# Score tiles of 8 heads by 16 positions, computed in the row halves of the TensorE array

## The edit

A tile now has 16 positions by 8 heads: the lower 64 rows of the array hold heads 0 to 7, the upper 64 heads 8 to 15, and each row half has its own matmul into a bank of its own. The positions of a group are finished in two phases of 16. The mask comes from a small bfloat16 product of hot and tri, and the bias from q_pos and toep in plain float32 for all groups, as matmuls of 64 rows by 64 columns of the array. The split of q_pos (pos_high on ScalarE, pos_low on VectorE) is gone, and so is the zeroing of future probabilities on GpSimd. All scores of group gg + 1 come ahead of the transposes of group gg, and with three or four chunks two of the transposes come ahead of the products with v, the rest behind them. Each load of q_pos and of toep becomes two.

```diff
-        toep_parts, toep_mask = sb("toep_parts", [P, BAND], F32R), sb("toep_mask", [P, BAND], F32R)
+        hot, tri = sb("hot", [P, P], BF16), sb("tri", [P, GI], BF16)
...
-        q_heads = [sb(f"q_heads{k}", [P, GI * H]) for k in range(2)]
-        q_split = [[sb(f"q_split_{name}{k}", [P, GI * H], F32R) for k in range(2)] for name in ("high", "low")]
-        q_pos = sb("q_pos", [P, 2, P // QI, QI * H])
-        pos_high = [sb(f"pos_high{k}", [P, GI * H], F32R) for k in range(2)]
-        pos_low = [sb(f"pos_low{k}", [P, GI * H], F32R) for k in range(2)]
+        q_heads = [sb(f"q_heads{k}", [P, GI * OCT]) for k in range(2)]
+        q_split = [[sb(f"q_split_{name}{k}", [P, GI * OCT], F32R) for k in range(2)] for name in ("high", "low")]
+        q_pos = sb("q_pos", [P, 2, P // QI, QI * OCT])
...
-                eng.dma_start(q_pos[rows:rows + HD, c % 2, :, H * i:H * (i + 1)], spread[i]).then_inc(ld_qpos[b * T + c], 16)
+                for half in range(2):
+                    rows = ROWS * half + HD * (QI - 1 - i)
+                    eng.dma_start(q_pos[rows:rows + HD, c % 2, :, OCT * i:OCT * (i + 1)],
+                                  spread[i][:, :, OCT * half:OCT * (half + 1)]).then_inc(ld_qpos[b * T + c], 16)
...
-            sp.dma_start(toep[0:ROWS, :],
-                         bass.AP(rel_scratch, 0, [[1, QI], [REL_COLS, HD], [1, BAND]])).then_inc(ld_toep, 16)
+            for half in range(2):
+                sp.dma_start(toep[ROWS * half:ROWS * (half + 1), :],
+                             bass.AP(rel_scratch, 0, [[1, QI], [REL_COLS, HD], [1, BAND]])).then_inc(ld_toep, 16)
...
+            pool.memset(hot[:], 0.0).then_inc(g_const, 1)
+            for half in range(2):
+                masked(hot[ROWS * half:ROWS * (half + 1)].rearrange("p (i h) -> p i h", h=OCT), 0, 1, [[-1, 2 * QI], [0, OCT]],
+                       ALU.not_equal, 1.0, 8 + half)
+            pool.wait_ge(g_const, 10)
+            pool.memset(tri[:], 0.0).then_inc(g_const, 1)
+            for half in range(2):
+                masked(tri[ROWS * half:ROWS * (half + 1)], 0, 1, [[-1, GI]], ALU.is_ge, NEG, 11 + half)
...
-                    pool.tensor_tensor(out[:].rearrange("p (i h) -> p i h", h=H), cols.unsqueeze(2).broadcast_to([P, GI, H]),
-                                       head_mask[:].unsqueeze(1).broadcast_to([P, GI, H]),
+                    pool.tensor_tensor(out[:].rearrange("p (i h) -> p i h", h=OCT), cols.unsqueeze(2).broadcast_to([P, GI, OCT]),
+                                       oct_mask[:].unsqueeze(1).broadcast_to([P, GI, OCT]),
                                        ALU.mult).then_inc(g_build, 2 // len(parts))
 
-            def future_zero(gg):
-
-                if gg >= 2:
-                    pool.wait_ge(pe_tra, (gg - 1) // G * NTR + TR0[(gg - 1) % G])
-                first = GI * (gg % G) + QI
-                pool.memset(prob_a[gg % 2][:, 0:GT - 1, first:first + GI - QI], 0.0).then_inc(g_zero, 1)
-
             def normalise_a(gg, t):
 
-                pool.wait_ge(v_rca, GT * gg + t + 1)
-                row = prob_a[gg % 2][:, t, 0:GI * (gg % G) + QI * (t + 1)]
+                pool.wait_ge(v_rca, 2 * gg + t // 2 + 1)
+                row = prob_a[gg % 2][:, t, 0:GI * (gg % G + 1)]
...
-                if gg == 0:
-                    pool.wait_ge(g_build, 2)
-                    pool.tensor_copy(toep_mask[ROWS:P], toep[ROWS:P]).then_inc(g_toep, 1)
-                    for k in range(2):
-                        pool.tensor_copy(pos_low[k][ROWS:P].rearrange("p (t n) -> p t n", t=GT), q_pos[ROWS:P, 0, 0:GT, :]).then_inc(g_toep, 1)
-                    pool.wait_ge(g_toep, 3)
...
-            def pos_halves(gg):
-                k, n = gg % 2, LARGE.index(gg)
-                act.wait_ge(ld_qpos[gg // T], 16 * QI)
-                act.wait_ge(pe_sa, GT * (gg - 1))
-                tiles = q_pos[0:ROWS, gg // T % 2, GT * (gg % T):GT * (gg % T + 1), :]
-                for half in range(2):
-                    copy(pos_high[k][half * ROWS:(half + 1) * ROWS].rearrange("p (t n) -> p t n", t=GT), tiles, a_pos)
...
             def exp_a(gg, t):
                 act.wait_ge(v_maxa, GT * gg + t + 1)
-                if t == 0:
-                    act.wait_ge(g_zero, gg + 1)
-                n = GI * (gg % G) + QI * (t + 1)
+                if t == 0 and gg >= 2:
+                    act.wait_ge(pe_tra, (gg - 1) // G * NTR + TR0[(gg - 1) % G])
+                n = GI * (gg % G + 1)
...
-            def scores_a(gg, t):
+            def scores_a(gg):
                 k, b, g = gg % 2, gg // G, gg % G
-                if t == 0:
-                    pe.wait_ge(g_build, 2 * (gg + 1))
-                    if gg in LARGE:
-                        pe.wait_ge(a_pos, 2 * (LARGE.index(gg) + 1))
-                        pe.wait_ge(v_pos, LARGE.index(gg) + 1)
-                    else:
-                        pe.wait_ge(ld_qpos[gg // T], 16 * QI)
-                    if g == 0:
-                        pe.wait_ge(v_prep, b * V_PREP + 2)
-                    if g == FULL:
-                        pe.wait_ge(g_half, 2 * b + 2)
-                        pe.wait_ge(g_toep, 3)
-                        pe.wait_ge(a_toep, 2)
-                        pe.wait_ge(v_toep, 1)
+                n = GI * (g + 1)
+                near = [max(0, GI * g + QI * (s + 1) - BAND) for s in range(GT)]
+                pe.wait_ge(g_build, 2 * (gg + 1))
+                if g == 0:
+                    pe.wait_ge(v_prep, b * V_PREP + 2)
+                if g == FULL:
+                    pe.wait_ge(g_half, 2 * b + 2)
+                if gg == 0:
+                    pe.wait_ge(g_const, 13)
+                if g < FULL:
+                    passes = ((q_heads[k], kT[b]), )
+                else:
+                    passes = [(q_split[q][k], keys[b]) for q, keys in ((0, kT_high), (0, kT_low), (1, kT_high))]
+                for ph in range(2):
+                    if gg > 0:
+                        pe.wait_ge(a_expa, GT * (gg - 1) + 2 * ph + 2)
+                    for m, (q, keys) in enumerate(passes):
+                        for half in range(2):
+                            rows = slice(ROWS * half, ROWS * (half + 1))
+                            pe.matmul(bank[:, 2 * ph + half, 0:n], q[rows, P * ph:P * (ph + 1)], keys[rows, 0:n],
+                                      start=(m == 0), stop=False, skip_group_check=True)
+                    for half in range(2):
+                        rows = slice(ROWS * half, ROWS * (half + 1))
+                        pe.matmul(bank[:, 2 * ph + half, GI * g + 2 * QI * ph:n], hot[rows, :], tri[rows, 0:GI - 2 * QI * ph],
+                                  start=False, stop=False, skip_group_check=True)
+                    if ph == 0:
+                        pe.wait_ge(ld_qpos[gg // T], 2 * 16 * QI)
                     if gg == 0:
-                        pe.wait_ge(ld_toep, 16)
-                        pe.wait_ge(g_const, 11)
-                if gg > 0:
-                    pe.wait_ge(a_expa, GT * (gg - 1) + t + 1)
-                n = GI * g + QI * (t + 1)
-                near = max(0, n - BAND)
-                rows = slice(P * t, P * (t + 1))
-                band = slice(BAND - n + near, BAND)
-                if g < FULL:
-                    if near:
-                        pe.matmul(bank[:, t, 0:near], q_heads[k][:, rows], kT[b][:, 0:near], start=True, stop=True)
-                    pe.matmul(bank[:, t, near:n], q_heads[k][:, rows], kT[b][:, near:n], start=True, stop=False)
-                    pe.matmul(bank[:, t, near:n], q_pos[:, gg // T % 2, GT * (gg % T) + t, :], toep[:, band],
-                              start=False, stop=True).then_inc(pe_sa, 1)
-                    return
-                for m, (q, keys) in enumerate(((0, kT_high), (0, kT_low), (1, kT_high))):
-                    pe.matmul(bank[:, t, 0:n], q_split[q][k][:, rows], keys[b][:, 0:n], start=(m == 0), stop=False,
-                              skip_group_check=True)
-                pe.matmul(bank[:, t, near:n], pos_high[k][:, rows], toep_parts[:, band], start=False, stop=False,
-                          skip_group_check=True)
-                pe.matmul(bank[:, t, near:n], pos_low[k][:, rows], toep_mask[:, band], start=False, stop=True,
-                          skip_group_check=True).then_inc(pe_sa, 1)
+                        pe.wait_ge(ld_toep, 2 * 16)
+                    for s in range(2):
+                        tile = 2 * ph + s
+                        end = GI * g + QI * (tile + 1)
+                        for half in range(2):
+                            rows = slice(ROWS * half, ROWS * (half + 1))
+                            last = pe.matmul(bank[ROWS * s:ROWS * (s + 1), 2 * ph + half, near[tile]:end],
+                                             q_pos[rows, gg // T % 2, GT * (gg % T) + tile, :],
+                                             toep[rows, BAND - end + near[tile]:BAND], start=False, stop=True,
```

(147 more changed lines are left out.)

## The program it belongs to

```python
scores = jnp.einsum('bhid,bhjd->bhij', q, k)
rel = jnp.einsum('bhid,pd->bhip', q, rel_key)
rel_idx = jnp.clip(j - i + p - 1, 0, p - 1)          # p = 256
bias = jnp.take_along_axis(rel, rel_idx, axis=3)
logits = jnp.where(j <= i, (scores + bias) * scale, -jnp.inf)
attn = jax.nn.softmax(logits, axis=-1)
out = jnp.einsum('bhij,bhjd->bhid', attn, v)
```

## The kernel as it stood

| | |
|---|---|
| median of 3 runs | 544.59 us (539.04 to 544.82) |
| profiled execution, its own time | 545.54 us |
| its span | 543.7 us |
| mean granted TensorE clock | 0.947 |
| TensorE busy, whole span | 489.9 us (90%) |
| VectorE, ScalarE, GpSimd busy | 401.8, 303.1, 222.6 us |
| TensorE, VectorE, ScalarE, GpSimd busy from 50 to 120 us | 63.15, 52.85, 48.01, 52.84 us, clock 1.00 |
| the same from 120 to 150 us | 25.36, 18.38, 15.70, 21.09 us, clock 0.83 |
| the same from 150 to 212 us | 54.08, 48.08, 41.47, 40.82 us, clock 0.97 |

### Its profile

The page is one execution under the profiler, slowest core; times in us unless marked ns, Lnnn a source line. Parts: engine busy times, 40 slices in busy tenths (PEclk is TensorE's granted clock), DMA queues, the critical chain, the costliest instruction groups (busy, mean ns, idle before and its releaser), DMA issues.

```text
span 543.7 us, 13144 instructions
## 1 busy us (share of the span) xinstructions
PE 489.9 (90%) x4639; PEld 406.0 (75%) x4639; DVE 401.8 (74%) x1159; ACT 303.1 (56%) x823; POOL 222.6 (41%) x346
## 2 busy tenths in 40 slices
PE   6799989897988887879999999999999999999892
PEld 3677878776776776668888888888788888888440
DVE  3426888653897776698888889884888889874466
ACT  2336777652767664246657656652566666664152
POOL 8546988636888653131222231221222211211044
PEclk9659999996989999889999999999999999999887
DMA  3400100000020000000000000000000000000001
GB/s 83 105 2 7 25 1 7 2 6 0 7 46 1 1 21 1 2 21 1 21 19 19 21 17 7 21 21 7 15 22 21 19 10 11 1 2 2 1 0 39
DMA packets 25440, 8.62 MB, mean 16 GB/s; under 512 B 11034, under 2 KB 25388, under 8 KB 25388
## 3 DMA queue, kind: packets, MB, share of 16 engines
q1 hardware_dynamic: 24044, 7.63, 5.6%
q10 hardware_dynamic: 1344, 0.30, 0.3%
HBM read 6.87 MB, written 1.06 MB: 15 GB/s over the span
## 4 chain that ended last, share of the span: by engine, by line
PE 56%; DVE 24%; ACT 9%; issue 6%; POOL 2%; DMA 1%; ACTq 0%; DVEq 0%; POOLq 0%
PE bank L685 11%; PE bank L878 9%; PE bank L985 8%; ACT prob_b L561 5%; DVE stat_a L1151 4%; DVE stat_b L1226 4%; PE bank L771 3%; PE bank L808 3%; DVE pos_low L1163 3%; PE bank L863 2%; PE bank L766 2%; PE bank L1078 2%; PE bank L767 2%; ACT prob_a L545 2%; PE bank L982 2%
## 5 line engine op out<-in xcount | busy, mean ns | idle before, releaser
L561 ACT ACTIVATE prob_b<-bank,stat_b 128x544 f32<-128x544 f32 x128 | 91.4, 714 | 106.5 <-DVE stat_b L1226 102.9
L407 POOL TENSOR_SCALAR prob_b<-prob_b,stat_b 128x544 f32<-128x544 f32 x64 | 46.0, 718 | 186.3 <-DVE stat_b L1232 186.3
L545 ACT ACTIVATE prob_a<-bank,stat_a 128x8 f32<-128x8 f32 (+42 forms) x128 | 60.6, 476 | 68.3 <-DVE stat_a L1151 67.6
L1226 DVE TENSOR_REDUCE stat_b<-bank 128x1 f32<-128x544 f32 x128 | 86.7, 719 | 13.3 <-PE bank L878 11.7
L394 POOL TENSOR_SCALAR prob_a<-prob_a,stat_a 128x8 f32<-128x8 f32 (+42 forms) x128 | 60.9, 484 | 56.4 <-DVE stat_a L1156 56.2
L1151 DVE TENSOR_REDUCE stat_a<-bank 128x1 f32<-128x8 f32 (+42 forms) x128 | 52.0, 418 | 34.6 <-PE bank L767 25.8
L685 PE MATMUL bank<-ident,prob_b 128*128 128x128 f32 (+1 forms) x576 | 76.5, 279 | 0.0
L985 PE MATMUL bank<-probT_a,v_pair 128*64 128x128 f32 x1024 | 70.4, 280 | 0.0
L685 PEld LDWEIGHTS bank<-ident,prob_b 128*128 128x128 f32 (+1 forms) x576 | 60.9, 139 | 9.7 <-issue 1.8
L685 PE MATMUL bank<-ident,prob_a 128*128 128x128 f32 (+3 forms) x320 | 49.0, 283 | 13.3 <-ACT outT_b L495 7.2
L985 PEld LDWEIGHTS bank<-probT_a,v_pair 128*64 128x64 f32 x1024 | 55.0, 137 | 7.8 <-issue 0.2
(11 more groups left out here) (190 smaller groups left out, 1075.4 us busy)
## 6 DMA issues: line engine op xcount, KB each, us to landing
w_pair<-in_L_xattn_Wkv SPq DMA_DIRECT2D x32, 64.0 KB, 2.0
w_pair<-in_L_xattn_Wq SPq DMA_DIRECT2D x16, 64.0 KB, 1.9
w_pair<-in_L_xattn_Wm SPq DMA_DIRECT2D x16, 64.0 KB, 2.0
q_pos<-q_scratch SPq DMA_DIRECT2D x60, 8.0 KB
q_scratch<-outT_b SPq DMA_DIRECT2D x2, 256.0 KB, 2.3
xwo_sb<-in_L_xattn_Wo SPq DMA_DIRECT2D x1, 512.0 KB
we_sb<-in_L_ffn_W SPq DMA_DIRECT2D x1, 512.0 KB
out_x<-prob_a SPq DMA_DIRECT2D x2, 256.0 KB, 2.3
```

The lines of the kernel that those rows point to most:

```text
L407: pool.tensor_scalar(row, row, stat_b[:, 2, 0:1], 1.0, ALU.mult, ALU.mult).then_inc(g_nb, 1)
L545: act.activation(prob_a[gg % 2][:, t, 0:n], bank[:, t, 0:n], ACT.Exp, bias=stat_a[:, 0, gg % 2, t:t + 1], scale=1.0, accum_out=stat_a[:, 1 ...
L561: act.activation(prob_b[i][:, h, :].rearrange("p (c n) -> p c n", c=2), bank[:, 2 * h:2 * h + 2, 0:KH], ACT.Exp, bias=stat_b[:, 0, h:h + 1 ...
L1226: dve.tensor_reduce(stat_b[:, 0, h:h + 1], bank[:, 2 * h:2 * h + 2, 0:KH], AX.XY, ALU.max, negate=True).then_inc(v_maxb, 1)
```

## Expected

The prediction took TensorE as nearest to its limit in the self-attention, with waits running through the split of q_pos. It summed 544.6 - 22 (large groups) - 4 (small groups) + 1.5 (start) to about 520 us; predicted 521, 80% between 507 and 538.

## Measured

The edit saved 3.1% of the run time.

The changed kernel takes 527.07 us (median of 4 runs, 522.19 to 527.37), the kernel before 543.77 us on the same chip (539.04 to 544.82): a ratio of 0.9689, 95% interval 0.962 to 0.9757. The profiled execution took 527.1 us, its span is 525.4 us, 18.3 us under the 543.7 us of before.

What follows compares the result with a forecast made beforehand.

Steps and rivals of the forecast that it cites:

- The row halves run together and halve the key passes: Self-attention scores: matmuls on the two row halves overlap, halving key-pass time, about 1.1 us less TensorE per large group.
- Position and mask cost what the split products did, plus 0.15 us: Scores of large groups: float32 bias in four overlapping quadrants costs about the two split products, the mask about 0.15 us.
- The rest of TensorE's work was put at no change: Large groups: beyond key passes, bias and mask no TensorE change was listed; 0.9 us less work per group.
- A large group takes 7.0 us, 6.3 of them work: Kernel before, 50 to 120 us: ten large groups take 7.0 us each, 6.3 us TensorE work, the rest waiting.
- The split of q_pos on the path: Large groups: the split, with VectorE's pos_low ahead of the maxima, leaves the chain of waits, saving some tenths of a us.
- The new order: Self-attention: all scores ahead of the transposes, named only in the slow case, where TensorE becomes the only limit.
- Twenty large groups, minus 22 us: Self-attention: twenty large groups become 1.1 us shorter each, 0.9 from TensorE's work, some tenths from the split; minus 22 us.
- Twelve small groups, minus 4 us: Self-attention: the twelve small groups, partly at the lower clock, give some 4 us.
- The start, plus 1.5 us: Kernel start: position loads double, and four more on the path cost about 1.5 us.
- The way to the other side: Large groups: quadrants don't overlap, float32 matmuls cost 3.6 us for 1.0, time near 560 us; slower by over 1%: 0.07.

## Looking back

### Why the prediction was right, and where its sum was off

The kernel was forecast at 521 us within 507 to 538, faster, and took 527.07 us beside 543.77. The direction and the range held; the largest term was too big, because position and mask cost more than it allowed for and the second batch row kept its waits.

The main cause of the measured gain is TensorE: it had less work, and it waited less. In the self-attention it is the engine nearest to its limit (busy for 56.7 of 63.2 us in the kernel before). The change shortens its work (with the key passes doubled the kernel took 0.9979 of the time before, no clear gain), takes a conversion on ScalarE and VectorE out of the chain that feeds it (put back, it cost 6.4 us), and leaves it hardly any other wait. The ten large groups of the first batch row show it with the clock at 1.00 throughout:

| kernel | length us | TensorE busy us | idle us |
|---|---|---|---|
| before | 63.2 | 56.7 | 6.5 |
| before, without the split of q_pos | 60.5 | 56.6 | 3.9 |
| changed | 54.4 | 53.3 | 1.1 |
| changed, split put back | 57.5 | 53.7 | 3.8 |
| changed, key passes doubled | 63.6 | 63.4 | 0.2 |
| changed, two transposes between the phases of scores | 61.5 | 53.7 | 7.8 |

So of 8.8 us, 3.4 are less work of TensorE, about 2.7 (3.1 seen from the other side) the split of q_pos that is gone, and about 2.7, the remainder, are other waits that went. The last share is a difference, not an experiment of its own. Two things may have made it, and no run separates them: the new order, and the lighter work of the engines around TensorE. Without the split the kernel before still had GpSimd busy for 46.6 us of these groups and VectorE for 41.0; in the changed kernel they are busy for 35.8 and 36.9 us.

That the forecast came as near as it did is in part luck: per large group of the first row it had 0.9 us of work and some 0.2 of waiting, and 0.34 us of work and 0.54 of waiting went. About half of that waiting, 0.27 us, stood in no term of the sum.

- **The row halves run together and halve the key passes.** Predicted was 1.1 us less per large group. Added up from the timelines, from each start to the next, the key passes of the ten groups took 21.6 us before and 12.1 us after, 0.95 us less per group. With the passes doubled again they took 22.4 us, the ten groups 9.2 us more, and the kernel a ratio of 0.9979 to the kernel before: the step held, and without it no gain is left that the interval (0.9932 to 1.0026) would show. The trace agrees with what the Trainium skill, page "TensorEngine Tiling (Array Packing)", section "Tiling Modes", says, that different tiles of the array load weights and multiply in parallel.
- **Position and mask cost what the split products did, plus 0.15 us.** This is the term that was mis-sized. By the same adding up, position and mask took 0.96 us per large group before and 1.44 us now (1.2 us of float32 products, 0.24 us of mask): 0.48 us more and not 0.15. The four quadrants do run together: their eight records, 402 ns long on average, all lie within 0.68 us. Even so they cost more than the two split products, and the columns are what costs: with 64 in place of 264 TensorE's work in the ten groups fell from 53.3 to 47.0 us.
- **The rest of TensorE's work was put at no change.** It took about 0.12 us more per group, above all the transposes (15.2 us in the ten groups, 14.5 before). So TensorE's work fell by 0.34 us per large group where 0.9 was forecast.
- **A large group takes 7.0 us, 6.3 of them work.** This was read from a window of 70 us that holds the ten groups and 6.8 us besides, small groups above all. The ten groups take 63.2 us, 6.3 each, with 5.7 us of work. The forecast gain doesn't rest on it, only the slow outcome below.
- **The split of q_pos on the path.** Predicted as some tenths per large group. Taken alone out of the kernel before, it gave 5.8 us (538.6 us), 0.3 us per group; put back into the changed kernel, as work that nobody reads, it cost 6.4 us (535.04 us). The forecast read it rightly from the chain of waits, which ran through VectorE's subtraction, and it is a third of the whole gain.
- **The new order was not in the sum.** It was seen as a risk only. With two transposes moved between the two phases of scores the kernel took 8.1 us more (ratio 0.9837): TensorE then waited for evacuated banks (4.0 us in the ten groups) and for normalised rows (2.2 us). VectorE kept its new order in that run, with the maxima ahead of the evacuations, so it prices a mismatch between the two engines and not the order of before. That the exponentials and the normalising of a group gain from a whole stretch of scores in which to finish is argued, not shown.
- **Twenty large groups, minus 22 us.** They gave 8.8 and 3.1 us, 11.9 together. In the second batch row TensorE's work fell as in the first (3.0 us) but its idle time stayed at 8 us. Its longest waits there were for q_low and k_low of the projections on VectorE (1.8 and 1.4 us), for an evacuation of the transposes on VectorE (1.8 us), for GpSimd's q_split_low (1.5 us) and for VectorE's o_masked (1.4 us). The projections are work that the change doesn't touch. That this is what keeps the gain away wasn't tried.
- **Twelve small groups, minus 4 us.** They gave 4.9 us (1.7 and 3.2), with 7.1 us less TensorE work. Rightly sized, though by the traces alone, and with some help of a clock of 0.88 for 0.83 in the second row.
- **The start, plus 1.5 us.** The delay came, but not ahead of the scores: the first position product starts 1.1 us later than before and waits 1.28 us for its loads, while the key passes, issued ahead of that wait, begin 0.5 us earlier. The stretch of the first small groups, which holds the delay, became 1.7 us shorter all the same.
- **The way to the other side**, quadrants that don't overlap (560 us), did not happen.

### What to carry to other kernels

Weigh what comes in as carefully as what goes out: the row halves saved 0.95 us of TensorE per group, and the float32 products and the mask that came with them took 0.48 back. When one engine is near its limit, a small conversion on another engine in the chain that feeds it is worth the time it delays, and the orders of two engines that hand work to each other have to be changed together. To know what a faster piece is really worth, double it and see what the end gives back.

### What the runs showed of the hardware

- TensorE doesn't keep the program's order between the row halves of its array. With three passes of the lower half ahead of three of the upper, the first passes of both lay within the same 0.48 us, the second ones within the 0.37 us that began 0.31 us later, and the ten groups took 54.6 us, as with paired passes (54.4). The Trainium skill, page "TensorE: Matmul & The Clock Gate", Part 3, section "The mechanism", says that matmuls stay in program order and only weight loads are pulled ahead; the measurement differs, and it decides.
- The granted clock rises at another moment from run to run with the same work. In the changed kernel it was 0.50 from 24 to 44 us; with the halves issued one after the other, which left the work as it was, it was 0.92 from 32 to 36 us and full after, and the six first groups took 26.7 us, not 31.3. In both TensorE had been busy without a break from 28 us on. This moves a span by 4 to 5 us (4.6 of the 4.9 us between these two lie there). The changed kernel alone shows the same two levels: one of its four runs took 522.19 us at a mean clock of 0.961, the others 527.04 to 527.37 us at 0.952.

```profile
36.00:40.00 4.00, 4.00 (x40) 2.09 (x38) 1.92 (x8) 1.57 (x8) 1.25 (x4) 0.50 0.11 10
```

```profile
36.00:40.00 4.00, 4.00 (x47) 2.32 (x48) 2.42 (x9) 2.32 (x10) 2.64 (x7) 1.00 0.20 18
```

Of these lines the first is the changed kernel, the second the one with the halves one after the other; the granted clock stands behind the busy times of the five engines, 1.2 GHz at 0.50 and 2.4 GHz at 1.00.
